# A Mamba and attention kernel: two padded buffers and a convolution shared by two engines, and two rotation buffers in another order

**Profile.** The page is one execution under the profiler, slowest core; times in us unless marked ns, Lnnn a source line. Parts: engine busy times, 40 slices in busy tenths (PEclk is TensorE's granted clock), DMA queues, the critical chain, the costliest instruction groups (busy, mean ns, idle before and its releaser), DMA issues.

```text
span 879.6 us, 19166 instructions
## 1 busy us (share of the span) xinstructions
PE 669.6 (76%) x5374; PEld 465.0 (53%) x5374; DVE 528.8 (60%) x1542; ACT 426.4 (48%) x908; POOL 371.3 (42%) x438
## 2 busy tenths in 40 slices
PE   1993888887941799992454999999997930899990
PEld 0430333324730799992231665656654730899990
DVE  6537999994463366553658677777713552466554
ACT  4224777775310365661553256665667310455650
POOL 6200899996277254542642021000005276345551
PEclk9997899998975799996577599999997965899996
DMA  7979999902011222215226111111002011222215
GB/s 211 330 220 226 225 227 217 212 12 72 0 43 52 64 74 71 71 53 151 55 91 237 33 51 42 38 37 36 19 1 73 7 39 51 71 74 71 73 48 153
DMA packets 87531, 84.32 MB, mean 96 GB/s; under 512 B 12065, under 2 KB 76697, under 8 KB 87193
## 3 DMA queue, kind: packets, MB, share of 16 engines
q1 hardware_dynamic: 81816, 71.73, 32.3%
q0 software_dynamic: 5632, 11.58, 4.0%
HBM read 37.95 MB, written 45.33 MB: 95 GB/s over the span
## 4 chain that ended last, share of the span: by engine, by line
PE 35%; POOL 6%; DVE 4%; issue 3%; ACT 3%; DMA 1%; SPq 0%; POOLq 0%; DVEq 0%; ACTq 0%
PE bank L617 6%; PE bank L626 6%; PE bank L1755 5%; PE bank L1694 4%; POOL xrows L384 3%; PE bank L1697 3%; PE bank L1731 2%; PE bank L1724 2%; PE bank L1728 2%; PE bank L1831 1%; PE bank L1766 1%; DVE X L232 1%; PE bank L1839 1%; PE bank L610 1%; POOL t_ln_rs L214 1%
## 5 line engine op out<-in xcount | busy, mean ns | idle before, releaser
L1573 DVE TENSOR_REDUCE t_peak<-bank 128x1 f32<-128x512 f32 (+2 forms) x192 | 107.3, 598 | 37.3 <-PE bank L1697 36.4
L774 POOL TENSOR_TENSOR UN<-work 128x512 f32<-128x512 f32 x64 | 82.3, 1299 | 71.7 <-DVE work L958 71.7
L420 ACT ACTIVATE m_dx_tiles<-bank,m_e_b1all 128x128 f32<-128x128 f32 x224 | 63.8, 368 | 60.6 <-PE bank L617 60.6
L420 ACT ACTIVATE t_v_tiles<-bank,t_e_b1all 128x128 f32<-128x128 f32 x224 | 63.9, 368 | 60.1 <-PE bank L617 60.1
L958 DVE TENSOR_TENSOR_SCAN work<-bank,work 128x512 f32<-128x512 f32 x64 | 76.8, 1217 | 7.6 <-POOL UN L774 7.0
L1081 PE MATMUL bank<-UN,ident 128*128 128x512 f32 x128 | 70.0, 628 | 14.7 <-POOL UN L774 14.2
L392 POOL DMA_INDIRECT results<-m_XC,m_e_to_row x56 | 53.6, 958 | 64.0 <-DVE m_XC L534 62.7
L392 POOL DMA_INDIRECT results<-t_A,t_e_to_row x56 | 53.7, 958 | 63.5 <-DVE t_A L534 62.3
L524 DVE COPY UN<-w1all 128x512 f32 x112 | 48.0, 428 | 41.2 <-PE bank L617 34.6
L1360 POOL COPY t_tabs<-t_v_tiles 128x128 f32 (+1 forms) x16 | 4.7, 296 | 158.4 <-PE bank L1755 155.1
L617 PE MATMUL bank<-m_XC,UN 128*128 128x128 f32 x448 | 60.9, 281 | 0.0
(11 more groups left out here) (316 smaller groups left out, 1545.0 us busy)
## 6 DMA issues: line engine op xcount, KB each, us to landing
xrows<-m_nothing SPq DMA_DIRECT2D x25, 1032.0 KB, 19.4
w1all<-in_e_w SPq DMA_DIRECT2D x6, 1024.0 KB, 12.5
work<-results SPq DMA_DIRECT2D x16, 256.0 KB, 4.5
m_dx_tiles<-xrows SPq DMA_DIRECT2D x56, 64.5 KB, 1.9
t_v_tiles<-xrows SPq DMA_DIRECT2D x56, 64.5 KB, 1.8
t_tabs<-stacks SPq DMA_DIRECT2D x32, 96.0 KB, 2.2
work<-stacks SPq DMA_DIRECT2D x32, 96.0 KB, 2.1
m_tabs<-in_e_b SPq DMA_DIRECT2D x1, 1536.0 KB, 6.2
```

What stands on the lines that cost most here:

```text
L420: ins = act.activation(e.hid[:, mp, f * P:f * P + P], core.tiles(2 + mp)[:, f, :], ACT.Gelu, bias=row(e.b1all, x)[:, f:f + 1])
L774: g.tensor_tensor(hc[:, k % 4, :], h[:, k % 2, :], c_sb[:, k % 2, :], ALU.mult).then_inc(hc_ready, 1)
L1573: v.tensor_reduce(peak[p][:, qt, a, ss[0]:ss[-1] + 1], bank[:, ACROSS[a], 0:len(ss) * w].rearrange("p (j n) -> p j n", n=w), AX_X, ALU.max ...
```

**Starting point.**

| what | us |
| --- | --- |
| median of 3 runs (lowest to highest) | 882.92 (879.12 to 883.43) |
| the profiled execution | 881.48 |
| its span in the profile | 879.6 |
| Mamba's front, of the span | 0 to about 76 |
| state scan | about 84 to 201 |
| VectorE's `split` of the first batch | 35.60 to 40.29 |
| VectorE's first add of the feed-forward's result to X | 225.21 |
| first `combine` of attention's front starts on VectorE | 412.11 |
| first multiplication by the sine on VectorE | 438.48 |

**Computes.**

```python
x = L0_attn_a_x                                  # (4, 512, 128)
x = x + _L0_attn_a_ref(_layernorm(x), ...)       # Mamba
x = x + _L0_ffn_ref(_layernorm(x), ...)          # 24 experts, the best 2 of each row
x = x + _L0_attn_b_ref(_layernorm(x), ...)       # attention
x = x + _L0_ffn_ref(_layernorm(x), ...)

def _L0_attn_a_ref(x, ...):
    x = x + _mamba(_layernorm(x, ln1_g, ln1_b), ...)
    h = relu(_layernorm(x, ln2_g, ln2_b) @ w1.T + b1)
    return x + h @ w2.T + b2

def _mamba(x, ...):
    xin, z = split(x @ in_proj_w.T)
    xp = pad(xin, 7 zeros ahead of each sequence)
    xc = silu(sum(xp[:, k:k + T, :] * conv_w[:, k] for k in range(8)) + conv_b)
    dt, Bmat, Cmat = split(xc @ x_proj_w.T)      # 8, 16, 16
    delta = softplus(dt @ dt_proj_w.T + dt_proj_b)
    # h = h * exp(delta * A) + delta * B * xc, y = sum over 16 states of h * C
    return ((y + xc * D_param) * silu(z)) @ out_proj_w.T

def _L0_attn_b_ref(x, ...):
    q, k, v = split(_layer_norm(x, ln1_g, ln1_b) @ Wqkv + bqkv)   # 16 heads of 8
    q = q * cos + _rotate_half(q) * sin
    k = k * cos + _rotate_half(k) * sin
    x = x + softmax(causal(q @ k.T / sqrt(8))) @ v @ Wo + bo
    return x + gelu(_layer_norm(x, ln2_g, ln2_b) @ W1 + b1) @ W2 + b2
```

**Patch.** In Mamba's front the two norms are measured once: the reciprocal deviation of both together is taken from the first mean and variance. VectorE writes the twice normed rows straight from X, and ScalarE's once normed rows for the residual come later. There are two padded buffers. TensorE does taps 0 to 3 of the convolution, into two alternating PSUM banks; VectorE adds taps 4 to 7 one after the other (`late_taps`), into DELTA. TensorE no longer waits at its start for all weights, and the loads are issued in another order. The addition of the bias b2 to X moves from before the scan to behind it, on GpSimd. ScalarE sets the leading semaphore values in place of GpSimd. In attention the norms are treated in the same way; `side` and `turnedqk` are doubled, all four joins come ahead of the rotation, and the split of a batch is interleaved with the rotation of the next.

```diff
@@ -208,7 +212,10 @@
 
     c = slice(b * TT, b * TT + TT)
     g.wait_ge(ln.mean_var_ready, b * TT + TT)
-    g.tensor_scalar(ln.ve[:, c], ln.mv[:, c, 1], EPS, None, ALU.add).then_inc(ln.var_eps_ready, 1)
+    if ln.again:
+        g.tensor_scalar(ln.ve[:, c], ln.mv[:, c, 1], 1.0 + EPS, EPS * EPS, ALU.mult, ALU.add).then_inc(ln.var_eps_ready, 1)
+    else:
+        g.tensor_scalar(ln.ve[:, c], ln.mv[:, c, 1], EPS, None, ALU.add).then_inc(ln.var_eps_ready, 1)
     g.tensor_scalar(ln.negmean[:, c], ln.mv[:, c, 0], -1.0, None, ALU.mult).then_inc(ln.var_eps_ready, 1)
     g.wait_ge(ln.var_eps_ready, 2 * b + 2)
@@ -654,12 +661,12 @@
     X1 = core.XN
     nothing = st.sb("nothing", [P, ZERO_ROWS * ROW])
     spare = core.UN[:].rearrange("p t d -> p (t d)")
-    xpad = spare[:, 0:NCONV - 1 + T]
     dt_sb, rest = spare[0:RANK, 520:520 + T], spare[0:96, 1032:1032 + T]
     mid = spare[0:96, 1544:1544 + T // 2].bitcast(BF16)
     batches = lambda x: x.rearrange("p (b n) -> p b n", n=T)
     XC = st.sb("XC", [P, NB, T])
     sz_rows1, bc_xT, dx_tiles = st.sb("sz_rows1", [P, NT * ROW]), st.sb("bc_xT", [P, 2 * T]), st.sb("dx_tiles", [P, AHEAD * ROW + 2 * FB * P])
+    xpad = [x[:, 0:NCONV - 1 + T] for x in (spare, dx_tiles)]
     SZ, DX = batches(sz_rows1[:, 0:NB * T]), batches(dx_tiles[:, 0:NB * T])
     DELTA = st.sb("DELTA", [P, NB, T])
@@ -688,7 +695,13 @@
     edge_set, nothing_set = st.sem("edge_set"), st.sem("nothing_set")
     a_exp, a_ready = st.sem("a_exp"), st.sem("a_ready")
     taps_ready, pick_ready = st.sem("taps_ready"), st.sem("pick_ready")
-    ln_x, ln_1, ln_2, ln_next = (Norm(st, n) for n in ("ln_x", "ln_1", "ln_2", "ln_next"))
+    ln_x, ln_2, ln_next = (Norm(st, n) for n in ("ln_x", "ln_2", "ln_next"))
+    ln_1 = Norm(st, "ln_1", of=ln_x)
+    TURN = (0, 1, 7, 3)
+
...
         @block.sync
         def _(sp):
-            for b in range(NB):
+            def load_x(b):
                 sp.dma_start(X[:, b * TT:b * TT + TT, :], io["x"][b].rearrange("(t p) d -> p t d", p=P)).then_inc(x_in[b], 16)
+
+            load_x(0)
             sp.dma_start(core.ident[:], io["ident"]).then_inc(core.consts_in, 16)
+            load_x(1)
+            sp.dma_start(vec[:], io["vec_a"]).then_inc(vec_in, 16)
+            sp.dma_start(convw[:], io["conv_w"]).then_inc(vec_in, 16)
+            sp.dma_start(win[:], io["in_proj_t"]).then_inc(win_in, 16)
+            load_x(2)
+            load_x(3)
             sp.dma_start(pick_s[:], io["pick"]).then_inc(pick_in, 16)
             sp.dma_start(a_neg[:], io["a_log"]).then_inc(alog_in, 16)
-            sp.dma_start(win[:], io["in_proj_t"]).then_inc(w_in, 16)
-            sp.dma_start(convw[:], io["conv_w"]).then_inc(vec_in, 16)
-            sp.dma_start(vec[:], io["vec_a"]).then_inc(vec_in, 16)
             sp.dma_start(wx[:, 0:RANK], io["x_proj_t"][:, 0:RANK]).then_inc(w_in, 16)
             for r in range(3):
...
         def _(g):
-            st.set_leads(g)
             g.memset(core.half[:], -0.5).then_inc(core.consts_set, 1)
-            g.memset(xpad[:, 0:NCONV - 1], 0.0).then_inc(edge_set, 1)
+            for x in xpad:
+                g.memset(x[:, 0:NCONV - 1], 0.0).then_inc(edge_set, 1)
             g.memset(nothing[:], 0.0).then_inc(nothing_set, 1)
             g.wait_ge(core.consts_set, 1)
-            for ln in (ln_x, ln_1):
+            for ln in (ln_1, ln_x):
                 for b in range(NB):
                     norm_pool(g, core, ln, b)
-
-            g.wait_ge(ln_x.normed, NT)
-            g.wait_ge(w_in, 16 * W_LOADS)
-            g.tensor_tensor(X[:], X[:], b2[:].unsqueeze(1).to_broadcast([P, NT, D]), ALU.add).then_inc(b2_added, 1)
-
 
             g.wait_ge(dx_ready, 1)
@@ -774,10 +787,14 @@
                 g.tensor_tensor(hc[:, k % 4, :], h[:, k % 2, :], c_sb[:, k % 2, :], ALU.mult).then_inc(hc_ready, 1)
             for b in range(NB):
                 norm_pool(g, core, ln_2, b)
-            g.wait_ge(b2_added, 1)
+            g.wait_ge(ln_x.normed, NT)
+            g.wait_ge(w_in, 16 * W_LOADS)
             for b in range(NB):
-                g.tensor_tensor(X[:, b * TT:b * TT + TT, :], X[:, b * TT:b * TT + TT, :],
-                                XA[:, b * TT:b * TT + TT, :], ALU.add).then_inc(xa_added, 1)
+                t = slice(b * TT, b * TT + TT)
+                g.tensor_tensor(X[:, t, :], X[:, t, :], XA[:, t, :], ALU.add).then_inc(b2_added, 1)
+                g.wait_ge(b2_added, b + 1)
+                g.tensor_tensor(X[:, t, :], X[:, t, :], b2[:].unsqueeze(1).to_broadcast([P, TT, D]),
+                                ALU.add).then_inc(xa_added, 1)
             norm_pool(g, core, ln_next, 0)
             norm_pool(g, core, ln_next, 1)
...
         def _(act):
-            for b in range(NB):
-                norm_scalar(act, ln_x, X, X1, b)
+            st.set_leads(act)
             act.wait_ge(vec_in, 32)
-            act.wait_ge(w_in, 16 * W_LOADS)
-            act.wait_ge(edge_set, 1)
+            act.wait_ge(edge_set, 2)
             def turned(b):
 
                 act.wait_ge(un_turned, b + 1)
-                act.activation(UT[:, b, :], bank[:, b, :], ACT.Identity, bias=vec[:, LN1B:LN1B + 1],
+                act.activation(UT[:, b, :], bank[:, TURN[b], :], ACT.Identity, bias=vec[:, LN1B:LN1B + 1],
                                scale=vec[:, LN1G:LN1G + 1]).then_inc(uT_ready, 1)
 
             def projected(b):
                 act.wait_ge(xin_ready, b + 1)
-                if b >= 1:
-                    act.wait_ge(conv_ready, LEAD + b)
-                act.activation(xpad[:, NCONV - 1:], bank[:, 4, :], ACT.Identity).then_inc(xpad_ready, 1)
+                act.wait_ge(late_done, LEAD + b - 1)
+                act.activation(xpad[b % 2][:, NCONV - 1:], bank[:, 4, :], ACT.Identity).then_inc(xpad_ready, 1)
                 act.wait_ge(z_ready, b + 1)
                 act.activation(SZ[:, b, :], bank[:, 5, :], ACT.Silu).then_inc(sz_ready, 1)
 
             def convolved(b):
-                act.wait_ge(conv_ready, LEAD + b + 1)
-                act.activation(XC[:, b, :], bank[:, 0, :], ACT.Silu,
+                act.wait_ge(late_done, LEAD + b + 1)
+                act.activation(XC[:, b, :], DELTA[:, b, :], ACT.Silu,
                                bias=vec[:, CONVB:CONVB + 1]).then_inc(xc_ready, 1)
 
             def time_step(b):
@@ -826,12 +840,19 @@
             projected(0)
             turned(1)
             turned(2)
+            projected(1)
+            turned(3)
             convolved(0)
-            turned(3)
-            for b in range(1, NB):
+            norm_scalar(act, ln_x, X, X1, 0)
+            norm_scalar(act, ln_x, X, X1, 1)
+            for b in range(2, NB):
                 projected(b)
-                time_step(b - 1)
-                convolved(b)
+                convolved(b - 1)
+                time_step(b - 2)
+                norm_scalar(act, ln_x, X, X1, b)
+            convolved(NB - 1)
+            time_step(NB - 2)
+            act.wait_ge(w_in, 16 * W_LOADS)
             time_step(NB - 1)
             act.preload_act_table(ACT.Exp)
...
         def _(v):
-            for b in range(NB):
+            def measure(b):
                 v.wait_ge(x_in[b], 16)
                 norm_stats(v, ln_x, X, b)
 
+            measure(0)
+            measure(1)
+            norm_apply(v, ln_1, X, UN, 0)
             v.wait_ge(core.consts_in, 16)
             v.wait_ge(vec_in, 32)
-            for j in range(NCONV):
+            for j in range(PE_TAPS):
...
             v.tensor_scalar(dskip[:], core.ident[:], vec[:, DSKIP:DSKIP + 1], None, ALU.mult).then_inc(taps_ready, 1)
-            for b in range(NB):
-                v.wait_ge(ln_x.normed, b * TT + TT)
-                norm_stats(v, ln_1, X1, b)
-                if b >= 1:
-                    norm_apply(v, ln_1, X1, UN, b - 1)
-            norm_apply(v, ln_1, X1, UN, NB - 1)
+            norm_apply(v, ln_1, X, UN, 1)
+            for b in range(2, NB):
+                measure(b)
+            for b in range(2, NB):
+                norm_apply(v, ln_1, X, UN, b)
+
+            def late_taps(b):
+                v.wait_ge(conv_ready, LEAD + b + 1)
+                total = DELTA[:, b, :]
+                for n, j in enumerate(range(PE_TAPS, NCONV)):
+                    if n:
+                        v.wait_ge(late_step, (NCONV - PE_TAPS - 1) * b + n)
+                    last = j == NCONV - 1
+                    v.scalar_tensor_tensor(out=total, in0=xpad[b % 2][:, j:j + T], scalar=convw[:, j:j + 1],
+                                           in1=total if n else bank[:, b % 2, :], op0=ALU.mult, op1=ALU.add)\
+                        .then_inc(late_done if last else late_step, 1)
 
             def split(b):
 
@@ -920,11 +954,17 @@
 
             v.wait_ge(pick_in, 16)
             v.tensor_copy(pick[:], pick_s[:].unsqueeze(2).to_broadcast([96, 32, P])).then_inc(pick_ready, 1)
-            for b in range(NB):
-                split(b)
+            late_taps(0)
```

(214 more changed lines are left out.)

**Effect.** The edit saved 4.7% of the run time.

The kernel takes 839.03 us after the change (836.98 to 844.62, 4 runs) against 881.64 us before (879.12 to 883.43). The ratio is 0.953, with a 95% interval of 0.948 to 0.958: 42.6 us less. The forecast was 850 us with a range of 841 to 862, so the change is faster than the range allowed. The profiled execution took 839.68 us, and its span is 837.8 us.

The account below looks back on a forecast made before the run. The prediction took Mamba's front to be bounded by a chain through one padded buffer, not by one engine. From 882.9 us it took 18 for Mamba's front and 15 for attention's: 850 us, 8 times in 10 between 841 and 862.

Parts of the forecast that it names:

- the overlap of batches: Mamba's front: with two buffers TensorE's and VectorE's work overlap, later three batches at about 9 us instead of 11.82.
- Mamba's 18 us: Mamba's front: it ends near 57 us, 18 us earlier, all on the path as the scan waits for the last batch.
- Attention's term: Attention's front: the first maxima start near 463 us instead of 478.56, 15 us earlier.
- the forecast's sum: Whole kernel: 882.9 us less 18 for Mamba's front and 15 for attention's gives 850 us.
- VectorE's four taps: Mamba's front: four dependent operations of about 0.75 us each, with their waits some 3.4 us a batch.
- The bias additions after the scan: GpSimd behind the scan: 4.95 us doubles, ending about 222 us, hidden as VectorE wants X at 225.21.
- ScalarE's four late norms in attention: Attention: these norms, 6.6 us, fit beside the maxima.
- The failed step: Attention's front: the cycle falls from about 12 to about 9 us a batch, TensorE at the low clock setting it.
- The way to the other side: Mamba's front: TensorE loses its clock in new waits, about 888 us; slower overall had a chance of 0.02.

**Why the prediction was wrong.**

The main cause of the 42.6 us is that both layers' fronts became shorter, and what follows moved forward with them. With Mamba's part of the change alone the kernel took 862.3 us against 880.4 us before, 18.1 us less; adding attention's part brought it to 839.0 us, another 23.2 us. The direction and the overlap of batches were forecast, and Mamba's 18 us came as forecast. Attention's term was too small, 15 us in place of 23.2, and what was to set its batches was wrong. These are 8.2 of the 11 us between 850 and 839.0; most of the rest is the kernel before, which stood at 882.9 us in the forecast's sum and took 880.4 us beside these kernels.

- **Mamba's front, forecast 18 us: the size was right.** The first transpose came 8.8 us earlier (16.85 to 8.09 us; 8 were forecast). A batch takes 8.55 us (about 9 forecast) instead of 11.82. VectorE's four taps took 3.1 us (3.4 forecast). The last split came 20.8 us earlier, 3 us more than forecast. Some of it was given back before attention's first combine, which started 17.0 us earlier: 1.1 us ahead of the first scan step (88.1 to 68.4), and up to 2.7 us in the scan and behind it, which vary; in four other kernels with the same Mamba part the combine started at 392.6 to 393.6 us instead of 395.1.
- **What of Mamba's change did it.** With all eight taps on TensorE and the two buffers kept, the kernel took 847.0 us, so VectorE's taps are worth 8.0 us. With one padded buffer in place of two it took 837.8 us, so nothing of the second buffer shows in the time. The remaining 10 us of the 18.1 fit the earlier start; the shorter norms and the new order of the loads were not tried apart. The forecast said that the overlap came "with two buffers"; the sum held, but that reason did not. It is the halved work of TensorE that shortens the batch, and TensorE still fills it: no idle time stands ahead of its matmuls between the convolutions at 29.62 and 38.17 us.
- **The bias additions after the scan, forecast hidden: right.** They end at 204.1 us, ahead of VectorE's need at 207.8 us. ScalarE's four late norms in attention (6.6 us forecast) took 6.25 us beside the maxima.
- **Attention's front, forecast 15 us: the term that was mis-sized.** It gave 22.3 us in the traces (66.45 to 44.14 us from combine to first maxima). The first transpose came 7.7 us nearer to the combine, as forecast (about 7). The failed step is the next one, that a batch would take about 9 us in place of about 12, "TensorE at the low clock then setting it". Measured from one batch's addition to V to the next were 4.76, 6.37 and 7.33 us, 18.5 us for the three where 27 were forecast. Before the change they were 11.82, 12.57 and 8.33 us, 32.7 us for the three and not 36.

From the timeline of the kernel before, the additions to V on VectorE and one projection to q on TensorE:

```profile
437.20 0.69 DVE L1527 TENSOR_TENSOR t_v_tiles<-bank,t_bv 128x512 f32<-128x512 f32 x1 [4.42 <-PE bank L1667]
...
449.02 0.68 DVE L1527 TENSOR_TENSOR t_v_tiles<-bank,t_bv 128x512 f32<-128x512 f32 x1
...
461.59 0.68 DVE L1527 TENSOR_TENSOR t_v_tiles<-bank,t_bv 128x512 f32<-128x512 f32 x1
...
469.92 0.68 DVE L1527 TENSOR_TENSOR t_v_tiles<-bank,t_bv 128x512 f32<-128x512 f32 x1
```

```profile
451.61 2.08 PE L1663 MATMUL bank<-t_turned,t_wqkv 128*128 128x512 f32 x2 [6.53 <-ACT t_turned L1410]
```

- **What set the batches instead.** TensorE was not at the low clock in them, and it set only the first. The low level seen before the change stood behind a wait that the change removes: the projection to q took 2.08 us after a wait of 6.53 us, and 1.02, 1.02 and 1.12 us in the last three batches after the change. The clock granted in the stretch rose from 0.68 to 0.77. Nor does the low clock give 9 us: in the first batch after the change, which runs at it, TensorE's steps from its q to the next one take 7.59 us (404.79 to 412.38), and at the high level 4.76 us (412.38 to 417.14). The latter is the distance of the first two batches. The other two are set by VectorE, which stood idle for 0.77 us of the 6.37 and not at all in the 7.33 us.
- **What filled the gap.** With one rotation buffer and the old order, but all else of the change, the kernel took 847.6 us, and the stretch from combine to maxima 52.9 us: 13.2 us of the stretch are the shortened norms with the joins ahead, which were not tried apart, and 8.8 us the buffers with the order. The second buffers alone brought 846.5 us; 1.1 us is within the spread of these kernels. The interleaving that they allow is worth 7.5 us. One buffer in the old order with idle matmuls in TensorE's waits had a stretch of 50.0 us (844.4 us in all): about 3 us of the 8.8 were the clock. Some 6 us remained with TensorE at the high clock, which leaves the handing over of one tile at a time between VectorE and ScalarE.
- **The way to the other side.** The forecast's way to a slower kernel was that TensorE loses its clock in the new waits of Mamba's front. It came only in the tail, where the granted clock was 0.50 in the last 5 us and the last projection to B and C took 1.96 us instead of 1.10. The taps of the last two batches ran at the high level, 3.70 us each.

From the first maxima to the end the kernel took 401.0 us before and 398.5 us after. In the other kernels this part took from 396.3 to 400.6 us, so the 2.5 us are within what varies from run to run, and no part of the change is shown to give them.

The Trainium skill, in "TensorE: Matmul & The Clock Gate", section "What's actually happening", gives the array two levels, 1.2 GHz when idle and 2.4 GHz when busy. The trace agrees: the same two matmuls of 512 columns took 2.08 us at a granted clock of 0.50 (402 to 409 us) and 1.02 us at 1.00 (416 to 424 us).

**What to carry to other kernels.**

When a change removes waits of TensorE, price a batch for each engine from rows, TensorE once at each level of its clock, and let the slowest set the distance. Here that is 7.6 us for TensorE at the low and 4.8 us at the high level, and 5.4 us for VectorE when GpSimd does not slow it; three batches were forecast at 27 us and took 18.5. Where two engines hand a tile to and fro, look at where each one's next step stands in its own program: a second buffer was worth about 1 us in the old order, and 8.6 us with the steps of two batches interleaved. And ask of each buffer which wait ends last without it; without the second padded buffer ScalarE copied a little later in each batch, and TensorE was still at its projections at that time.

**What the runs showed of the hardware.**

Eight idle matmuls of 128x512, whose results nobody reads, made a stretch shorter: 50.0 us against 52.9 us, as TensorE kept its high clock where it had waited 5.1 and 3.2 us before. The medians of the two kernels are 844.4 and 847.6 us, with ranges that overlap.

VectorE's two-input operations on SBUF became slow while GpSimd multiplied. From the timeline of the change:

```profile
417.95 1.28 DVE L1594 TENSOR_TENSOR t_A<-t_A,t_front 128x512 f32<-128x512 f32 x2
...
423.08 2.94 POOL L1379 TENSOR_TENSOR t_A<-t_front,t_turn_odd 128x512 f32<-128x512 f32 x2
...
423.36 3.20 DVE L1594 TENSOR_TENSOR work<-work 128x512 f32<-128x512 f32 x2
```

The same pair of subtractions took 1.28 us in one batch and 3.20 us in the next, during GpSimd's product, which itself took 2.94 us instead of the 2.50 us of the first two batches. This costs about 1.9 us in that batch: without it VectorE's work would fill 5.4 of its 7.33 us. It does not touch the batch of 6.37 us. The Trainium skill, in "GPSIMD Engine Reference", section "Specifications", says that GpSimd shares its SBUF interfaces with VectorE and names instructions with two SBUF inputs as a case of contention; the two rows agree with it.
